# Forming h and e by whole chunks of eight row tiles, with x loaded ahead of adj

## The diff under test

The rows are centered by VectorE in whole chunks. TensorE turns the centered rows, before any factor is applied; ScalarE clips them to zero as it copies them out of PSUM. The factors of a row, `diag` times one over its deviation, are applied by VectorE as it takes the product with `W` out of PSUM. GpSimd scales the clipped `h` by one over the deviation and adds it to `e`, where an identity product on TensorE added it before. ScalarE squares and clips whole chunks, and VectorE sums the squares. `par` multiplies `diag` and no longer `W`. The loads of `diag` move to the sync engine, and all of `x` is asked for before the first load of `adj`.

```diff
+        total, mean, ssq, std, rstd = (stat[:, k, :] for k in range(5))
         hv = h_acc[:].rearrange("p t g r -> p (t g r)")[:, 0:T * D].rearrange("p (t d) -> p t d", d=D)
-        scaled = v_rep[:].rearrange("p s j d -> p (s j d)").rearrange("p (b t d) -> p b t d", b=2, t=CHUNK)
-        h_turned = v_t[:].rearrange("p (b k r) -> p b k r", b=2, k=2)
+
+        turned = v_rep[:].rearrange("p s j d -> p (s j d)").rearrange("p (b k r) -> p b k r", b=2, k=4)
         fin_square = work[:, 0, 0:TAIL + 1, :]
         fin_z = work[:, 0, 8:8 + TAIL + 1, :]
...
@@ -169,13 +172,15 @@
 
             load_x(0)
             load_x(1)
+            sp.dma_start(diag[:, 0:TU], diag_u.rearrange("(p t) -> p t", t=TU)).then_inc(diag_in, 16)
+            sp.dma_start(diag[:, TU:T], diag_i.rearrange("(p t) -> p t", t=TI)).then_inc(diag_in, 16)
+            for c in range(2, CHUNKS):
+                load_x(c)
             for p in range(PANELS):
                 for k in range(GROUPS):
                     if p >= 2:
                         sp.wait_ge(step_done, 2 * (p - 2) + (1 if k < 2 * WIDE // LOAD else 2))
                     load(p, k)
-                    if p == 0 and k < CHUNKS - 2:
-                        load_x(k + 2)
 
             stores = 0
...
-            def scale(c):
+            def scale_h(c):
+                pool.wait_ge(rstd_ready, c + 1)
+                pool.wait_ge(clipped, c + 1)
+                nc.gpsimd.tensor_tensor(hv[:, chunk(c), :], hv[:, chunk(c), :], over_d(rstd[:, chunk(c)]),
+                                        ALU.mult).then_inc(hv_ready, 1)
+
+            def add_h(c):
+                pool.wait_ge(product_taken, 2 * c + 2)
                 pool.wait_ge(hv_ready, c + 1)
-                at_least(pool, scaled_flipped, 2 * (c - 1))
-                nc.gpsimd.tensor_tensor(scaled[:, c % 2], hv[:, chunk(c), :], over_d(diag[:, chunk(c)]),
-                                        ALU.mult).then_inc(scaled_ready, 1)
+                nc.gpsimd.tensor_tensor(e[:, chunk(c), :], e[:, chunk(c), :], hv[:, chunk(c), :],
+                                        ALU.add).then_inc(e_ready, 1)
 
...
-            pool.wait_ge(diag_in, 2 * 16)
             for c in range(CHUNKS):
-                scale(c)
+                scale_h(c)
+                add_h(c)
...
-            def spread(c):
-                act.wait_ge(mean_ready, c + 1)
-                for t in range(CHUNK * c, CHUNK * c + CHUNK):
-                    last = nc.scalar.activation(e[:, t, :], xr[:, t, :], ACT.Square, bias=neg_mean[:, t:t + 1],
-                                                accum_out=ssq[:, t:t + 1])
-                last.then_inc(squared, 1)
+            def square(c):
+                act.wait_ge(centered, c + 1)
+                nc.scalar.activation(e[:, chunk(c), :], hv[:, chunk(c), :], ACT.Square).then_inc(squared, 1)
+
+            def root(c):
+                act.wait_ge(x_var, c + 1)
+                nc.scalar.activation(std[:, chunk(c)], ssq[:, chunk(c)], ACT.Sqrt, bias=eps[:],
+                                     scale=1.0 / D).then_inc(x_std, 1)
+
+            def take_turned(c):
+                act.wait_ge(rows_flipped, c + 1)
+                at_least(act, e_product, 2 * (c - 1))
+                nc.scalar.activation(turned[:, c % 2].rearrange("p k r -> p (k r)"), h_sum[c % 2][:],
+                                     ACT.Relu).then_inc(turned_ready, 1)
+
+            def clip(c):
                 act.wait_ge(squared, c + 1)
-                nc.scalar.activation(ssq[:, chunk(c)], ssq[:, chunk(c)], ACT.Sqrt, bias=eps[:],
-                                     scale=1.0 / D).then_inc(x_std, 1)
-
-            def normalize(c):
-                act.wait_ge(shift_ready, c + 1)
-                for t in range(CHUNK * c, CHUNK * c + CHUNK):
-                    last = nc.scalar.activation(hv[:, t, :], xr[:, t, :], ACT.Relu, bias=shift[:, t:t + 1],
-                                                scale=rstd[:, t:t + 1])
-                last.then_inc(hv_ready, 1)
-
-            def take_turned(c):
-                for half in range(2):
-                    act.wait_ge(scaled_flipped, 2 * c + half + 1)
-                    at_least(act, e_summed, 2 * (c - 1) if half == 0 else 0)
-                    nc.scalar.copy(h_turned[:, half].rearrange("p k r -> p (k r)"),
-                                   h_sum[half][:, 0:2 * P]).then_inc(h_turned_ready, 1)
+                nc.scalar.activation(hv[:, chunk(c), :], hv[:, chunk(c), :], ACT.Relu).then_inc(clipped, 1)
 
             for c in range(CHUNKS):
-                spread(c)
-                normalize(c)
-                if c > 0:
-                    take_turned(c - 1)
-            take_turned(CHUNKS - 1)
+                square(c)
+                take_turned(c)
+                root(c)
+                clip(c)
 
...
-            def mean(c):
+            def center_rows(c):
                 dve.wait_ge(x_in[c], 16)
                 nc.vector.tensor_reduce(total[:, chunk(c)], xr[:, chunk(c), :], AX_X, ALU.add).then_inc(dve_step, 1)
-                dve.wait_ge(dve_step, c + 1)
-                nc.vector.tensor_scalar(neg_mean[:, chunk(c)], total[:, chunk(c)], -1.0 / D, None,
-                                        ALU.mult).then_inc(mean_ready, 1)
-
-            def shift_of(c):
+                dve.wait_ge(dve_step, 2 * c + 1)
+                nc.vector.tensor_scalar(mean[:, chunk(c)], total[:, chunk(c)], 1.0 / D, None,
+                                        ALU.mult).then_inc(dve_step, 1)
+                dve.wait_ge(dve_step, 2 * c + 2)
+                nc.vector.tensor_tensor(hv[:, chunk(c), :], xr[:, chunk(c), :], over_d(mean[:, chunk(c)]),
+                                        ALU.subtract).then_inc(centered, 1)
+
+            def var(c):
+                dve.wait_ge(squared, c + 1)
+                nc.vector.tensor_reduce(ssq[:, chunk(c)], e[:, chunk(c), :], AX_X, ALU.add).then_inc(x_var, 1)
+
+            def inverse(c):
                 dve.wait_ge(x_std, c + 1)
-                nc.vector.reciprocal(rstd[:, chunk(c)], ssq[:, chunk(c)]).then_inc(rstd_ready, 1)
+                nc.vector.reciprocal(rstd[:, chunk(c)], std[:, chunk(c)]).then_inc(rstd_ready, 1)
                 dve.wait_ge(rstd_ready, c + 1)
-                nc.vector.tensor_tensor(shift[:, chunk(c)], neg_mean[:, chunk(c)], rstd[:, chunk(c)],
-                                        ALU.mult).then_inc(shift_ready, 1)
-
-            def take_e(c):
+                nc.vector.tensor_tensor(gain[:, chunk(c)], diag[:, chunk(c)], rstd[:, chunk(c)],
+                                        ALU.mult).then_inc(gain_scaled, 1)
+
+            def take_product(c):
+                dve.wait_ge(gain_scaled, c + 1)
                 for odd in range(2):
-                    dve.wait_ge(e_summed, 2 * c + odd + 1)
-                    nc.vector.tensor_copy(e[:, chunk(c), :].rearrange("p (k o) d -> p o k d", o=2)[:, odd],
-                                          h_sum[2 + odd][:, 0:4 * D].rearrange("p (k d) -> p k d", d=D)
-                                          ).then_inc(e_ready, 1)
+                    dve.wait_ge(e_product, 2 * c + odd + 1)
+                    nc.vector.tensor_tensor(e[:, chunk(c), :].rearrange("p (k o) d -> p o k d", o=2)[:, odd],
+                                            h_sum[2 + odd][:, 0:4 * D].rearrange("p (k d) -> p k d", d=D),
+                                            gain[:, chunk(c)].rearrange("p (k o a) -> p o k a", o=2, a=1)[:, odd]
+                                            .to_broadcast([P, 4, D]), ALU.mult).then_inc(product_taken, 1)
 
...
+            center_rows(0)
+            center_rows(1)
+            var(0)
             dve.wait_ge(w_in, 6 * 16)
-            for k in range(2):
-                last = nc.vector.tensor_scalar(w_both[:, k, :], w_both[:, k, :], par[:, k, 0:1], par[:, k, 1:2],
+            dve.wait_ge(diag_in, 2 * 16)
+            for kind, part in ((0, slice(0, TU)), (1, slice(TU, T))):
+                last = nc.vector.tensor_scalar(diag[:, part], diag[:, part], par[:, kind, 0:1], par[:, kind, 1:2],
                                                ALU.mult, ALU.mult)
-            last.then_inc(w_ready, 1)
-            shift_of(0)
-            mean(1)
-            shift_of(1)
-            for c in range(2, CHUNKS):
-                mean(c)
-            shift_of(2)
-            take_e(0)
-            shift_of(3)
-            take_e(1)
+            last.then_inc(gain_ready, 1)
+            dve.wait_ge(gain_ready, 1)
+            inverse(0)
+            center_rows(2)
+            var(1)
+            take_product(0)
+            inverse(1)
+            center_rows(3)
+            var(2)
+            take_product(1)
+            inverse(2)
+            center_rows(4)
+            var(3)
+            inverse(3)
+            take_product(2)
+            var(4)
+            inverse(4)
             turn(0, 0, 4)
-            shift_of(4)
```

(121 more changed lines are left out.)

## The computation

```python
h = maximum(layernorm(x), 0)            # x: 5120 x 64, over the 64 columns, eps 1e-5
u = par_u[0]*par_u[1] * (diag_u[:, None] * h[:2048] @ W_u) + h[:2048]
i = par_i[0]*par_i[1] * (diag_i[:, None] * h[2048:] @ W_i) + h[2048:]
e = concatenate([u, i])
g = adj @ (adj.T @ e)                   # adj: 5120 x 5120
out = x + layernorm(g) * ln_gamma + ln_beta + h
```

## Where the time went without the edit

| what | value |
|---|---|
| time, median of 3 runs | 429.17 us (428.94 to 429.42) |
| the profiled execution's own time | 428.47 us |
| span of the profile | 426.4 us |
| TensorE matmul busy | 386.7 us, 91% of the span |
| VectorE busy | 283.2 us, 66% |
| ScalarE busy | 82.8 us, 19% |
| GpSimd busy | 31.8 us, 7% |
| TensorE busy from 0 to 10, 10 to 20, 20 to 30 us | 0.00, 2.32, 4.36 us |
| TensorE busy from 30 to 300 us | 270 of 270 us |
| granted TensorE clock from 20 to 30, 30 to 40, 40 to 110 us | 0.71, 0.95, 1.00 |
| DMA share from 10 to 60 us | 1.05 to 1.06, at 386 to 387 GB/s |
| ScalarE, one chunk: squares, root, normalize | 2.66, 0.31, 2.76 us |
| ScalarE, one 128 x 512 copy out of PSUM (line 291) | 0.585 us |
| VectorE, one 128 x 512 reduction; one 128 x 512 sum (line 356) | 0.69; 0.551 us |
| VectorE, one chunk's two copies of e out of PSUM | 0.75 us |
| TensorE, four transposes of a chunk (line 418) at a clock of 1.00 | 0.59 us |

### Its profile

One profiled execution on the slowest core, in us unless ns is written; L12 is line 12 of the kernel. 1 busy time (PEld: TensorE's weight loads), 2 busy tenths in 40 slices (PEclk: granted clock), 3 DMA queues, 4 the chain that ended last, 5 costly groups with the idle time before them and its releaser, 6 DMA issues.

```text
span 426.4 us, 10630 instructions
## 1 busy us (share of the span) xinstructions
PE 386.7 (91%) x4888; PEld 167.3 (39%) x4888; DVE 283.2 (66%) x329; ACT 82.8 (19%) x267; POOL 31.8 (7%) x42
## 2 busy tenths in 40 slices
PE   0259999999999999999999999999999999998780
PEld 0124434434343343343434344343433433434370
DVE  0318793796399099459829928964990994694254
ACT  3799131003004001200400300030040012004021
POOL 3010930000000000000000000000000000000036
PEclk9969999999999999999999999999999999999995
DMA  6999990799299399759919957993993997000003
GB/s 221 385 387 388 386 343 2 252 388 347 96 390 387 120 331 386 271 178 387 386 55 392 387 196 257 386 345 101 390 387 114 336 386 266 2 2 2 2 2 123
DMA packets 55820, 108.31 MB, mean 254 GB/s; under 512 B 2752, under 2 KB 3776, under 8 KB 55776
## 3 DMA queue, kind: packets, MB, share of 16 engines
q1 hardware_dynamic: 54816, 107.49, 69.1%
q10 hardware_dynamic: 896, 0.09, 0.2%
q0 software_dynamic: 64, 0.07, 0.0%
HBM read 106.32 MB, written 1.31 MB: 252 GB/s over the span
## 4 chain that ended last, share of the span: by engine, by line
PE 89%; ACT 3%; POOL 2%; DMA 2%; DVE 2%; ACTq 1%; issue 0%; POOLq 0%; DVEq 0%
PE v_sum L450 42%; PE h_sum L474 33%; PE h_sum L489 9%; PE v_flip L457 2%; DMA w_both<-L_gnn_W_i_dram 2%; ACT h_acc L271 1%; POOL work L241 1%; ACT e L261 1%; PE h_sum L429 1%; PE h_sum L437 1%; POOL xr L243 1%; PE h_sum L418 1%; ACTq L252 0%; DVE h_acc L356 0%; POOLq L43 0%
## 5 line engine op out<-in xcount | busy, mean ns | idle before, releaser
L343 DVE STREAM_TRANSPOSE work<-work 128x1024 f32<-128x1024 f32 x200 | 227.7, 1207 | 0.0
L450 PE MATMUL v_sum<-work,e 128*64 128x512 f32 x800 | 180.7, 600 | 0.0
L474 PE MATMUL h_sum<-work,v_rep 32*64 32x512 f32 x2560 | 139.9, 589 | 0.6 <-ACT v_rep L296 0.6
L356 DVE TENSOR_TENSOR h_acc<-h_sum,h_acc 128x512 f32<-128x512 f32 (+1 forms) x72 | 35.1, 551 | 95.9 <-PE h_sum L474 90.4
L450 PEld LDWEIGHTS v_sum<-work,e 128*64 128x64 f32 x800 | 54.6, 137 | 107.4 <-issue 106.5
L474 PEld LDWEIGHTS h_sum<-work,v_rep 32*64 32x64 f32 x2560 | 56.9, 132 | 82.1 <-issue 81.3
L291 ACT COPY v_t<-v_sum 128x512 f32<-128x512 f32 x10 | 5.9, 585 | 272.6 <-PE v_sum L450 272.6
L489 PE MATMUL h_sum<-work,v_rep 32*64 32x256 f32 x1280 | 38.7, 389 | 2.6 <-DVE h_acc L356 2.6
L489 PEld LDWEIGHTS h_sum<-work,v_rep 32*64 32x64 f32 x1280 | 29.2, 136 | 15.8 <-issue 8.2
L241 POOL TENSOR_TENSOR work<-work,gamma 128x512 f32<-128x512 f32 x4 | 5.5, 1375 | 355.4 <-DVE work L399 355.4
L302 ACT COPY v_rep<-v_flip 32x256 f32<-32x256 f32 x80 | 29.0, 363 | 1.2
(11 more groups left out here) (58 smaller groups left out, 93.1 us busy)
## 6 DMA issues: line engine op xcount, KB each, us to landing
work<-adj_dram SPq DMA_DIRECT2D x100, 1024.0 KB, 14.3
xr<-x_dram SPq DMA_DIRECT2D x5, 256.0 KB, 9.1
out_dram<-xr SPq DMA_DIRECT2D x8, 128.0 KB, 1.8
out_dram<-xr SPq DMA_DIRECT2D x1, 256.0 KB, 2.2
w_both<-L_gnn_W_u_dram ACTq DMA_DIRECT2D x2, 16.0 KB, 7.6
w_both<-L_gnn_W_i_dram ACTq DMA_DIRECT2D x2, 16.0 KB, 7.4
gamma<-L_gnn_ln_gamma_dram POOLq DMA_DIRECT2D x1, 32.0 KB, 6.8
beta<-L_gnn_ln_beta_dram POOLq DMA_DIRECT2D x1, 32.0 KB, 7.4
```

Source lines behind the costliest of these rows:

```text
L343: nc.vector.transpose(pair, pair).then_inc(pair_turned, 1)
L356: nc.vector.tensor_tensor(rows, sums, rows, ALU.add).then_inc(h_taken, 1)
L450: last = nc.tensor.matmul(v_sum[p % 2][D * h:D * h + D, :], e[:, 2 * u + h, :], work[:, p % 2, 2 * u + h, :], start=u == 0, stop=u == PAIR ...
L474: last = nc.tensor.matmul(h_sum[g][D * h:D * h + D, 0:WIDE * SQ].rearrange("d (t r) -> d t r", r=SQ), v_rep[SQ * g:SQ * g + SQ, s, jb, :], ...
```

## Forecast, written ahead of the run

TensorE was taken to bound the kernel once it has `e`, whose making is exposed ahead. An 11.1 us earlier start, 4.2 us less work and 1.04 moved ahead gave 16.3, less up to 2 for turning: 413 us, range 408.5 to 417.5.

## On the chip

Faster: a run takes 2.9% less time than it did.

The changed kernel takes 417.02 us (median of 4 runs, 416.06 to 418.74), where the kernel before took 429.08 (428.94 to 429.42) beside it. The ratio is 0.9712, with a 95% interval of 0.9685 to 0.9738: 12.1 us less.

A forecast was written before the change was run, and what follows sets the result against it.

The forecast's parts named there:

- The start of the first pairs: Panel 0: the first pairs start near 17.2 us instead of 28.34, 11.1 us earlier.
- the landing of `W`: Ahead of panel 0: `W` lands at about 12.1 us, as two loads fewer are issued ahead of it.
- GpSimd's sum of 1.04 us: Behind `W`'s landing, ahead of the first pairs: GpSimd adds `h` in 1.04 us, after VectorE's pieces.
- ScalarE's whole-chunk instructions: Making of `e`: ScalarE's 5.7 us a chunk shrinks to four whole-chunk instructions, about 2.1 us.
- The work between the pairs: TensorE in panel 0: four identity products of 1.06 leave, 4.2 us; one product with `W`, 1.04, moves ahead.
- the later chunks arrive in time: Panel 0's later chunks: VectorE needs about 3.4 us a chunk and GpSimd 2.1, against 5.4 on TensorE.
- may cost up to 2 us: End of panel 0: the last two chunks share VectorE with the turning, 4.62 for four pairs; up to 2 us lost.
- sixteen pairs turned by 46.6 us: First wide step: the sixteen pairs it needs are turned just as it is due, near 46.6 us.
- `x` ahead of `adj`: Loads: delays panel 0 by some 3 us, which still lands before its pairs.
- everything behind panel 0 would merely move forward: Behind panel 0: all only moves forward, as loads are much shorter than TensorE's work per panel.
- The way in which the kernel might have become slower: Panel 0: `e` late at each chunk, clock low, half chunks 3.19 instead of 1.87, 432 us; slower has chance 0.03.
- the first `v_flip`: End of panel 0's pairs: it comes near 43.6 us instead of 59.91, 16.3 us sooner.

## Afterwards

### Why the prediction was right in direction and short of its sum

**The main cause.** The kernel is 12.1 us faster, for the most part because `e` reaches TensorE sooner: the first pairs start at 14.86 us instead of 28.34, and the first wide step 10.5 us sooner. From there both kernels take 36.21 us per panel. The last 1.6 us lie in the last narrow step of the two profiled executions, at a higher clock after than before. Two parts were shown by runs. The loads alone, put into the kernel before, bring `W` from 12.67 to 8.84 us and the time to 425.44 us, a ratio of 0.9903. The order of the queues alone, with old instructions and old loads, brings the first pairs from 28.34 to 23.19 and the time to 423.48 us, a ratio of 0.9878: in the kernel before, chunk 0's `e` stood behind ScalarE's squares and normalizing of chunk 1 and its squares of chunk 2. The product of the two is 0.978, against 0.9712 measured, so some 0.7% (3 us) is left for the rest. By the start of the first wide step, which the clock of the last steps does not touch, the loads are worth 2.6 us and the order 3.5, and 4.4 of the 10.5 us are left. No run took this rest apart: the identity products that are gone, the shorter way through the engines, less what the change gives back. The order tried is not exactly the order of the change, so the split is near, not exact.

**The start of the first pairs.** It was forecast at 17.2 us, 11.1 sooner; it is 14.86, 13.5 sooner. The term that was off is the landing of `W`, put at 12.1 us and measured at 8.84. It had been reckoned from two issues fewer alone. But the four issues of `W` took 0.51 to 0.62 us each where the last three had taken 1.01, 1.46 and 0.87, and the last landed 5.3 us behind its issue instead of 6.9. The landing differs between executions: over all profiled kernels it lay between 8.84 and 10.25 us with the loads of the change, and between 12.64 and 12.91 with those of before. From there to the first pairs 5.1 us were forecast, though the pieces that were named add up to 4.7, and 6.0 were measured. The last piece was to be GpSimd's sum of 1.04 us; but TensorE forms chunk 1's product with `W` ahead of the pairs, and that took 1.97 us (12.89 to 14.86). With the old loads back in the changed kernel `W` landed at 12.91 us, the pairs started at 18.92 and the kernel took 422.67 us.

**ScalarE's whole-chunk instructions** were given as the reason for that start. They are shorter, as forecast, but they are not where the time came from: with the square and the clip put back to eight tile instructions each, ScalarE needs some 4.1 us a chunk and the kernel took 417.60 us, which is no measurable difference. (Tiles at the 5.7 us a chunk of before were not tried in the new order.) What counted in ScalarE's share was what stood ahead of what in its queue.

**The work between the pairs.** The forecast took 5.2 us off TensorE between the first pairs and the first `v_flip`: four identity products of 1.06 us, and one product with `W` of 1.04 us moved ahead. Those instructions are gone from there. But the stretch grew from 31.6 to 34.6 us instead of shrinking to 26.4. This is the step that failed: that the later chunks arrive in time, and that the turning by VectorE, which shares the last two chunks, "may cost up to 2 us". To have sixteen pairs turned by 46.6 us, in four groups of 4.62 us, VectorE had to begin by about 28 us. In fact it stood still for 4.13 us, to 31.19 us, waiting for ScalarE's root of chunk 4, which was queued behind a copy that waited for TensorE's transposes in the middle of chunk 2. The four pairs were turned behind that wait, chunk 3's product was taken behind the turning, and TensorE waited 4.71 us for it. Behind this hole TensorE ran at a low clock, 0.50 from 36 to 42 us: sixteen products with `W` took 1.97 us instead of 1.04, and forty matmul records of pairs 10.52, where thirty-two had taken 7.02 (8.8 for forty). Holes and clock are some 7 of the missing 8 us.

Turning the four pairs ahead of the wait for that root, and nothing else, gave 412.18 us: 4.8 less, with the clock at 1.00 from 25 to 55 us. From the first pairs to `v_flip` that kernel takes 29.1 us, so 5.4 of the missing 8.2 come back. Taking chunk 3's product ahead of the wait instead, and leaving the turning behind it, gave 417.37 us: the hole then opened ahead of chunk 4's pairs, with 5.85 us. So it was VectorE's late start on the turning, not the single wait of TensorE, that set the end of panel 0.

**The rest.** That `x` ahead of `adj` would do no harm held: no wait of TensorE from 5 to 60 us is put down to a load of `adj`. That everything behind panel 0 would merely move forward held too. The delay of panel 0 by the loads of `x`, put at some 3 us, is more than the rows give: the 768 KB moved ahead would take 2.0 us at the 386 GB/s of the profile, an estimate. The way in which the kernel might have become slower, with a low clock through all of panel 0, came true for one stretch, behind the hole. Its price of 432 us is not reached by the clock alone: nine more half chunks at 3.19 instead of 1.87 us would make some 425 of the 413, also an estimate. The surplus at the start, 2.3 us, and the loss in the work, 8.2, put the first `v_flip` 5.8 us later than forecast. The time, 417.02, is 4.0 us above the 413 that was given; in the two profiled executions 1.6 us of the 5.8 came back in the last narrow step, which ran at a higher clock after than before. That the time still lies within the 408.5 to 417.5 that were given is in part luck: `W` landed 3.3 us sooner than was reckoned, and the last step ran faster, and these two, which the forecast did not have, stand for 4.9 us against the loss of 8.2.

### What to carry to other kernels

Where several engines hand chunks round, write down for each engine what stands ahead of each instruction in its queue, and follow a wait back through every queue it passes: here chunk 0 waited for two chunks it did not need, and later the turning waited for a root that it did not need. Put work that is ready ahead of a wait that is not, and look for the next such place when the first is mended, as a hole that is closed in one queue can open again behind the same late start. An engine's busy time per chunk tells little while it is under the pace of the slowest; the order told more.

### What the runs showed of the hardware

**A row's factor as operand has a price on ScalarE.** A tile of 128 x 64 normalized with two columns as bias and scale took 0.345 us (2.76 for eight); the same size clipped without a column took 0.158 (1.26 for eight), 0.187 less. The Trainium skill, "ScalarE: Activation LUTs", section "What ACT_TABLE_LOAD costs", gives about 93 ns for each such pointer operand; by that rule two cost 0.186, and the trace agrees.

**A short VectorE instruction can wait for a GpSimd one.** In the changed kernel a product of 128 x 8 on VectorE takes 0.17 us while GpSimd is idle but 1.23 us beside GpSimd's sum of 128 x 512; the timeline shows both.

```profile
12.82 1.27 POOL L231 TENSOR_TENSOR e<-e,h_acc 128x512 f32<-128x512 f32 x1 [2.09 <-DVE e L346]
12.88 1.23 DVE L339 TENSOR_TENSOR gain<-diag,stat 128x8 f32<-128x8 f32 x1
...
20.21 0.17 DVE L339 TENSOR_TENSOR gain<-diag,stat 128x8 f32<-128x8 f32 x1
```

GpSimd's sum ends at 14.09 us, the product at 14.11. The Trainium skill, "SBUF — State Buffer", section "SBUF: two separate sides", says that a VectorE instruction with two SBUF inputs and a GpSimd one that reads SBUF cannot run together: the first to start holds a shared pair of ports to its end. The trace agrees. It cost about a microsecond at this place, off the chain of waits.

**The clock.** In the changed kernel TensorE did nothing from 32.2 to 36.9 us. The granted clock was 1.00 from 30 to 35 us, and 0.50 from 36 to 42 us, the lower of its two levels, 1.2 GHz; under work it was back at 1.00 from 43 us on. With VectorE turning four pairs ahead of its wait for chunk 4's root, TensorE had two shorter holes of 0.48 and 1.51 us there, and the clock stayed at 1.00 from 25 to 55 us. The Trainium skill, "TensorE: Matmul & The Clock Gate", Part 1, says that TensorE's clock gate is throttled by default and opened by activity; the trace agrees.
